# Score bias, score additions, output scaling, row reads and PSUM banks of a windowed-attention and mixture-of-experts kernel: what five edits to its order of work do

## The chip, the cores and the metric

One core of a Trainium2 chip runs the kernel once. The metric is the device time of that execution in microseconds (us), from its launch to its end; lower is better. Five engines work side by side: TensorE (PE in the profile; its weight loads are PEld), VectorE (DVE), ScalarE (ACT), GpSimd (POOL) and SyncE (SP), which issues nearly all DMAs.

## The reference

Input x is 2 x 32 x 32 x 64 float32, 2048 tokens in 32 windows of 8 x 8.

```python
# 1. windowed attention, 8 heads of 32, added to x
t = layernorm(x, eps=1e-6) @ W_prep + b_prep          # q_n, q, k, k_m, v
score = bias + einsum(q_n, pat_n) + einsum(q, k) + einsum(k_m, pat_m)   # per window and head, 64 x 64
score = (score - mean(score)) / sqrt(var(score, ddof=1) + 1e-5)          # along keys
x = x + (score @ v) @ W_fin + b_fin
# 2. 8 experts of 64 -> 256 -> 64, top 2 of a softmax router, added to x
z = layernorm(x, eps=1e-5); logits = z @ Wr + br; top 2, weights renormalised
h = gelu((layernorm(z) * ln_g[e] + ln_b[e]) @ W1[e] + b1[e]);  y = h @ W2[e] + b2[e]
x = x + sum over the top 2 of weight * y
```

`pat_n`, `pat_m` and `bias` are relative tables of 15 x 15 places, gathered by the offset between two tokens.

## The kernel before, in words

**Stages.** Tokens are normalised and turned (XF). TensorE then makes two tables, m (tile TAM) and n (TAN), and multiplies the tokens with windows of them (`pattern`, L563). The m part lies by token and is needed by window, so it goes out to DRAM and comes back: 16 tiles TMG of 256 KB are written (L343, `moved_out`), then, when all 16 have landed, eight reads of 512 KB fill SCN, each with all 128 partitions and two window pairs (L348, `moved_in`). `mixed_keys` (L578) makes the keys Y while the writes run, `pattern("n")` the n part, and `turned` (L588) transposes its 16 tiles; VectorE adds 12 of them into SCN (L1111) and ScalarE with GpSimd the other four (L950, L447). All of these additions wait for all reads.

**The score stage.** It runs in steps t = 0 to 15, one window pair each. At even t TensorE computes the scores of pairs t and t+1 (L616, banks 0 and 1) and the values of t+2 and t+3 (L600). At each t it multiplies scores and values of pair t-1 (`weighted`, L682). Between them VectorE adds PSUM and SCN into SR, one pair at each t (L1279), after the pieces of step t-1. ScalarE copies values (L939) and outputs (OR, L997) and squares even pairs; GpSimd squares odd pairs (L453). SR has three buffers.

**Groups of four pairs, j = 0 to 3.** `at_step(j, lag)` gives the step at which each piece of group j stands: lag 5 sums of squares (`ss`), 6 their transposes (`st`), 7 the variance and inverse root on VectorE (`score_variance`, RSC), 8 the outputs scaled (`scaled_outputs`, L1224, ON), 9 their transposes (`on`), 10 the output matmuls (`y`), 11 residual and moments, and on GpSimd the inverse roots RZ (L461 to L467), 12 `tokens_normalised` (Z2, L1246), 13 transposed tokens (`x2`) and their split in high and low half, 14 router logits (`lg`, L781), 16 gates transposed (`gt`, L794), sent through DRAM by SyncE and read back broadcast (L356, L362).

**The expert stage.** From step LAG = 16 on, u = t - 16 runs over 16 units (4 groups x 4 expert pairs). Per unit TensorE makes four `hidden` products (L704 and L705, banks 0 to 3), ScalarE the GELU (L962), TensorE the `down` product of the unit before (L716, banks 4 and 5), and VectorE the gate (L1196, L1200). The late pieces of groups 1 to 3 stand between units.

**What sets the order.** `make_plan` and `pe_steps` list, in TensorE's own order, which use takes which PSUM bank. `before`, `at_fill` and `at_drain` turn the list into semaphore counts: a use waits until the bank's last use was read. In the late steps `ss`, `st`, `y`, `x2`, `lg`, `gt` and `out` shared bank 6 or 7. Every engine runs its own program in order, so what waits holds up all that is behind it.

**The shift of the bias** b1 (`shift_bias`, L489) is 16 matmuls of 64 x 128 weights with one column, four at each of the steps 1 to 4; VectorE adds the result to b1 at step 4 (L1287).

## Time and profile before

| what | us |
|---|---|
| two runs, median (lowest to highest) | 190.46 (187.81 to 193.11) |
| the profiled execution, its own time | 188.23 |
| its span, first to last instruction | 186.5 |
| outside the span | 1.7 |
| mean granted TensorE clock, share of full | 0.96 |

The profile records one execution; its span is the time between its first and last instruction. Rows of a timeline give the start, the length and, in brackets, how long the engine stood idle before and what released it. The time of a DMA runs from its issue to its landing.

### The profile page before, as it was taken

What the parts mean: (1) busy time and instruction counts of PE and PEld (TensorE: products, weight loads), DVE (VectorE), ACT (ScalarE), POOL (GpSimd) and SP (SyncE); (2) the same over time, 40 slices, a digit from 0 to 9 for tenths busy, and PEclk for the clock granted to TensorE, in tenths of its full rate; (3) what the DMA queues carried; (4) which work ended last, traced back from release to release, by engine and by line L of the source; (5) the groups of instructions that cost most, each with busy time, mean ns of one, the idle gap of its engine ahead of it and who ended that gap; (6) DMA issues with size and microseconds to landing.
All of it is one profiled execution on the core that took longest, in us unless ns stands there. A gap on an engine that the chain in (4) does not pass through costs nothing.

```text
span 186.5 us, 4273 instructions
## 1 busy us (share of the span) xinstructions
PE 161.8 (87%) x1584; PEld 97.1 (52%) x1584; DVE 116.4 (62%) x336; ACT 102.7 (55%) x201; POOL 47.2 (25%) x86
## 2 busy tenths in 40 slices
PE   6999999999959997949757999599899599969992
PEld 6866422336957774835644545445366355515531
DVE  2785687885982358387587056868345942693543
ACT  0665867878352777747363556055675146545540
POOL 5836648000943040362080000007000150000000
PEclk9999999999996999999997999979999879999998
DMA  5959996895000000000001500002600034001600
GB/s 169 241 176 217 319 345 217 300 403 206 2 0 4 4 4 0 4 0 4 5 0 35 192 3 0 4 0 76 181 0 5 0 115 143 0 0 45 210 5 28
DMA packets 11780, 17.06 MB, mean 91 GB/s; under 512 B 2472, under 2 KB 8240, under 8 KB 11632
## 3 DMA queue, kind: packets, MB, share of 16 engines
q1 hardware_dynamic: 11152, 16.51, 27.9%
q10 hardware_dynamic: 608, 0.28, 0.5%
q8 instruction: 13, 0.21, 0.5%
q14 instruction: 7, 0.06, 0.1%
HBM read 12.00 MB, written 4.78 MB: 90 GB/s over the span
## 4 chain that ended last, share of the span: by engine, by line
PE 51%; DVE 21%; DMA 11%; issue 5%; SPq 4%; ACT 3%; POOL 3%; DVEq 0%
PE PS L716 11%; PE PS L704 6%; PE PS L705 6%; DMA SCN<-moved 6%; PE PS L682 3%; PE PS L616 3%; PE PS L588 3%; PE PS L757 3%; PE PS L563 2%; PE PS L770 2%; SPq L343 2%; PE PS L693 2%; DMA moved<-TMG 2%; POOL RS L411 2%; DMA XR<-in_x 2%
## 5 line engine op out<-in xcount | busy, mean ns | idle before, releaser
L962 ACT ACTIVATE HR<-PS,B1P 128x512 f32<-128x512 f32 x64 | 39.7, 691 | 27.4 <-PE PS L705 27.4
L716 PE MATMUL PS<-HR,W2s 128*64 128x512 f32 x128 | 31.1, 609 | 0.0
L704 PE MATMUL PS<-X,W1H 128*128 128x512 f32 x64 | 29.0, 453 | 0.0
L705 PE MATMUL PS<-X,W1L 128*128 128x512 f32 x64 | 27.6, 432 | 0.0
L939 ACT ACTIVATE BV<-PS 64x256 f32<-64x256 f32 x32 | 12.3, 384 | 10.2 <-PE PS L600 9.8
L682 PE MATMUL PS<-BV,SR 128*64 128x66 f32 x256 | 11.0, 227 | 7.2 <-DVE SR L1279 5.3
L1279 DVE TENSOR_TENSOR SR<-PS,SCN 128x512 f32<-128x512 f32 x16 | 10.7, 689 | 10.3 <-PE PS L616 9.8
L716 PEld LDWEIGHTS PS<-HR,W2s 128*64 128x64 f32 x128 | 8.0, 140 | 15.5 <-issue 15.2
L704 PEld LDWEIGHTS PS<-X,W1H 128*128 128x128 f32 x64 | 13.4, 209 | 4.3 <-issue 1.8
L453 POOL TENSOR_TENSOR SQ<-SR 128x512 f32<-128x512 f32 x8 | 8.3, 1041 | 28.0 <-DVE SR L1279 28.0
L705 PEld LDWEIGHTS PS<-X,W1L 128*128 128x128 f32 x64 | 13.5, 211 | 2.6
L682 PEld LDWEIGHTS PS<-BV,SR 128*64 128x64 f32 x256 | 8.8, 137 | 9.6 <-DVE SR L1279 5.8
L461 POOL TENSOR_SCALAR RZ<-MV 128x4 f32<-128x4 f32 x4 | 0.9, 214 | 48.3 <-DVE MV L1043 48.3
L869 ACT ACTIVATE TMG<-PS 128x512 f32<-128x512 f32 x16 | 10.5, 666 | 4.6 <-PE PS L563 4.5
L1256 DVE TENSOR_TENSOR X<-PS,X 64x512 fp32r<-64x512 f32 x4 | 2.8, 694 | 14.4 <-ACT X L969 14.4
L1196 DVE SCALAR_TENSOR_TENSOR GM<-PS,B,GB 128x512 f32<-128x512 f32 x12 | 8.9, 745 | 3.6 <-PE PS L716 3.5
L447 POOL TENSOR_TENSOR SCN<-HOP,SCN 128x512 f32<-128x512 f32 x4 | 6.1, 1560 | 14.4 <-ACT HOP L950 14.4
L616 PE MATMUL PS<-Y,XF 64*64 64x256 f32 x128 | 9.6, 421 | 0.0
L997 ACT ACTIVATE OR<-PS 128x264 f32<-128x264 f32 x16 | 6.2, 390 | 6.0 <-PE PS L682 5.1
L563 PE MATMUL PS<-TAM,XF 64*32 64x512 f32 x128 | 8.8, 635 | 0.7 <-ACT TMG L869 0.4
L563 PE MATMUL PS<-TAN,XF 64*32 64x512 f32 x128 | 8.9, 642 | 0.2
L836 DVE COPY TMG<-PS 128x512 f32<-128x512 f32 x8 | 6.0, 755 | 4.7 <-PE PS L563 4.7
(139 smaller groups left out, 283.5 us busy)
## 6 DMA issues: line engine op xcount, KB each, us to landing
moved<-TMG SPq DMA_DIRECT2D x16, 256.0 KB, 3.5
SCN<-moved SPq DMA_DIRECT2D x8, 512.0 KB, 6.9
GB<-gates SPq DMA_DIRECT2D x32, 128.0 KB, 3.0
W1R<-in_W SPq DMA_DIRECT2D x2, 512.0 KB, 7.1
W1E<-in_W SPq DMA_DIRECT2D x2, 256.0 KB, 5.2
W2s<-in_W SPq DMA_DIRECT2D x1, 512.0 KB, 4.3
out<-XR SPq DMA_DIRECT2D x4, 128.0 KB, 2.5
REL<-in_rel SPq DMA_DIRECT2D x2, 225.0 KB, 5.0
```

The source lines that it names most:

```text
L453: G.tensor_tensor(SQ[:, t, :], SR[t % 3][:, :], SR[t % 3][:, :], ALU.mult).then_inc(sqp_ready, 1)
L563: last = nc.tensor.matmul(PS[before[(kind, 2 * m + r)][0]][32 * u:32 * u + 32, :], XF[rows, :, token], window, start=True, stop=True)
L616: m = nc.tensor.matmul(dst, XF[rows, 2 * (t + a) + b, :], Y[rows, 4 * g:4 * g + 4, t // 2, C * b:C * b + C], start=True, stop=True)
L682: m = nc.tensor.matmul(dst, SR[t % 3][:, (2 * h + b) * C:(2 * h + b) * C + C], BV[t % 4][:, b, h, :, :].rearrange("p g d -> p (g d)"), sta ...
L704: nc.tensor.matmul(ps[:, :], W1H[:, col:col + P], X2[:, j * 512:j * 512 + 512], start=True, stop=False)
L705: end(nc.tensor.matmul(ps[:, :], W1L[:, col:col + P], X2[:, j * 512:j * 512 + 512], start=False, stop=True), "h", n)
L716: m = nc.tensor.matmul(ps[d * C:d * C + C, :], W2s[:, 2 * (2 * ep + d) + c, :], HR[(4 * u + 2 * c + d) % 8][:, :], start=(c == 0), stop=(c ...
L869: return A(dst, src, ACT.Copy)
L939: last = A(BV[tv % 4][g * C:g * C + C, :, :, g, 0:HD].rearrange("p b h d -> p (b h) d"), PS[b][g * C:g * C + C, 0:256].rearrange("p (n d) ...
L962: A(HR[n % 8][:, :], PS[b][:, :], ACT.Gelu, bias=B1P[:, col:col + 1]).then_inc(bank_drained[b], 1)
L1196: V_.scalar_tensor_tensor(out=dst[:, :], in0=PS[b][:, :], scalar=B2[:, ep:ep + 1], in1=GB[:, j % 2, ep, :], op0=ALU.add, op1=ALU.mult).the ...
L1279: V_.tensor_tensor(SR[t % 3][:, :].rearrange("p (h b o) -> p h b o", h=4, b=2), PS[t % 2][:, :].rearrange("p (h b o) -> p h b o", h=4, b=2 ...
```

## The change

1. The 16 matmuls of `shift_bias` stand in one block between `mixed_keys` and `pattern("n")`, the two row halves in turn; VectorE adds them there. Steps 1 to 4 lose them.
2. VectorE adds the scores of pairs t and t+1 together at even t, ahead of the other pieces of step t and step t+1.
3. `scaled_outputs` goes from VectorE to GpSimd; the new `rsc_ready` tells GpSimd that the inverse roots are there. The normalisation Z2 of group 0 goes from VectorE to ScalarE, with a bias RN of two more small operations on GpSimd.
4. SCN is read in 16 DMAs of 256 KB in place of eight of 512 KB. Each fills 32 partitions (tokens 0 to 31 or 32 to 63 of one half g) with four window pairs. The first eight wait for the first eight writes only, and stand in SyncE's order behind all 16 write issues; the others wait for the last eight.
5. In the late steps `st`, `gt` and `out` take bank 7, `lg` bank 7 (6 for group 1) and comes before `y`; `ss` comes after the units' work, and that of group 3 one step earlier; its ScalarE copy moves with it. At step 1 TensorE waits for the addition of tile 13 and issues six 128 x 128 products into bank 3 that nobody reads.

```diff
--- before.py
+++ after.py
@@ -74,6 +74,7 @@
+    plan += [(("b1", r), 4 + r, 1) for r in range(2)]
@@ -85,7 +86,8 @@
-    return 4 * j + lag + (1 if j >= 2 and (7 if j == 2 else 8) <= lag < 16 else 0)
+    return 4 * j + lag + (1 if j >= 2 and (7 if j == 2 else 8) <= lag < 16 else 0) \
+        - (1 if j == 3 and lag == 5 else 0)
@@ -99,9 +101,6 @@
-    if 1 <= t <= 4:
-        s += [(("b1", t - 1, r), 4 + r, 1 if t == 4 else 0) for r in range(2)]
@@ -110,14 +109,14 @@
-    s += late(5, (("ss",), 6))
...
-    return s + late(9, (("on", 1), 7)) + late(13, (("x2",), 6)) + late(10, (("y",), 6)) \
-        + late(6, (("st",), 6)) + late(14, (("lg",), 7)) + late(16, (("gt",), 6)) + late(LAG + 5, (("out",), 6))
+    return s + late(9, (("on", 1), 7)) + late(13, (("x2",), 6)) + late(14, (("lg",), 6 if t == at_step(1, 14) else 7)) \
+        + late(10, (("y",), 6)) + late(5, (("ss",), 6)) + late(6, (("st",), 7)) + late(16, (("gt",), 7)) \
+        + late(LAG + 5, (("out",), 7))
@@ -191,6 +190,8 @@
+        rn_at = cursor[0]
+        cursor[0] += 32
@@ -212,6 +213,7 @@
+        RN = nc.alloc_sbuf_tensor_at("RN", [P, 4], F32, offset=rn_at)
@@ -267,7 +269,7 @@
-        moved_out = sem("moved_out")
+        moved_out = [sem(f"moved_out{half}") for half in range(2)]
@@ -289,6 +291,7 @@
+        rsc_ready = sem("rsc_ready")
@@ -309,7 +312,7 @@
-        N_MOVED = 16 * 8
+        N_MOVED = 16 * 16
@@ -341,12 +344,15 @@
-                             TMG[:, tile, :].rearrange("p (g f) -> p g f", g=2)).then_inc(moved_out, 16)
-            sp.wait_ge(moved_out, 16 * 16)
+                             TMG[:, tile, :].rearrange("p (g f) -> p g f", g=2)).then_inc(moved_out[tile // 8], 16)
...
-            for k in range(NPAIR // 2):
-                sp.dma_start(SCN[:, 2 * k:2 * k + 2, :, :, :].rearrange("p t b h o -> p (t b h o)"),
-                             rows[:, 4 * k:4 * k + 4, :].rearrange("p w f -> p (w f)")).then_inc(moved_in, 16)
+            for half in range(2):
+                sp.wait_ge(moved_out[half], 16 * 8)
+                for k in range(4):
+                    for g in range(2):
+                        lo = C * g + HD * half
+                        sp.dma_start(SCN[lo:lo + HD, 4 * k:4 * k + 4, :, :, :].rearrange("p t b h o -> p (t b h o)"),
+                                     rows[lo:lo + HD, 8 * k:8 * k + 8, :].rearrange("p w f -> p (w f)")).then_inc(moved_in, 16)
@@ -452,6 +458,20 @@
+                    if t != at_step(j, 8):
+                        continue
+                    q0 = (4 * j) % 8
+                    pool.wait_ge(rsc_ready, j + 1)
+                    pool.wait_ge(*drained("o", 4 * j + 3))
+                    if j >= 1:
+                        pool.wait_ge(*filled("on", j - 1, 0))
+                        pool.wait_ge(*filled("on", j - 1, 1))
+                    for q in range(4):
+                        G.tensor_tensor(ON[:, q, :, :, :].rearrange("p w h d -> p h w d"), OR[:, q0 + q, :, :, 0:HD],
+                                        RSC[:, q, :, :].unsqueeze(3).to_broadcast([P, 4, 2, HD]),
+                                        ALU.mult).then_inc(on_ready, 1)
+                        pool.wait_ge(on_ready, 4 * j + q + 1)
+                for j in range(NG):
@@ -459,7 +479,12 @@
-                    G.tensor_tensor(r12, work, NHALF[:, 0:4], ALU.pow).then_inc(rz_ready, 1)
+                    if j:
+                        G.tensor_tensor(r12, work, NHALF[:, 0:4], ALU.pow).then_inc(rz_ready, 1)
+                    else:
+                        step(G.tensor_tensor(r12, work, NHALF[:, 0:4], ALU.pow))
+                        step(G.tensor_scalar(RN[:, :], MV[:, 0:4, 0], -1.0, None, ALU.mult))
+                        G.tensor_tensor(RN[:, :], RN[:, :], r12, ALU.mult).then_inc(rz_ready, 1)
@@ -480,17 +505,19 @@
-            def shift_bias(e, r):
-                rows = slice(C * r, C * r + C)
-                if e == 0:
-                    begin("b1", 0, r)
-                for c in range(2):
-                    m = nc.tensor.matmul(PS[4 + r][:, 2 * e + c:2 * e + c + 1],
-                                         W1E[rows, e * HID + c * P:e * HID + c * P + P],
-                                         LNB[rows, 4 * r + e:4 * r + e + 1], start=True, stop=True)
-                if e == 3:
-                    end(m, "b1", 3, r)
+            def shift_bias():
+                for r in range(2):
+                    begin("b1", r)
+                for e in range(4):
+                    for c in range(2):
+                        for r in range(2):
+                            rows = slice(C * r, C * r + C)
+                            m = nc.tensor.matmul(PS[4 + r][:, 2 * e + c:2 * e + c + 1],
+                                                 W1E[rows, e * HID + c * P:e * HID + c * P + P],
+                                                 LNB[rows, 4 * r + e:4 * r + e + 1], start=True, stop=True)
+                            if (e, c) == (3, 1):
+                                end(m, "b1", r)
@@ -662,6 +689,9 @@
+            pe.wait_ge(w1e_in, 32)
+            pe.wait_ge(lnb_in, 32)
+            shift_bias()
@@ -719,6 +749,10 @@
+                if t == 1:
+                    pe.wait_ge(*drained("s", 13))
+                    for _ in range(6):
+                        nc.tensor.matmul(PS[3][:, 0:P], IDN[:, :], IDN[:, :], start=True, stop=True)
@@ -727,11 +761,6 @@
-                    elif kind == "b1":
-                        if a == 0:
-                            pe.wait_ge(w1e_in, 32)
-                            pe.wait_ge(lnb_in, 32)
-                        shift_bias(a, use[2])
@@ -921,7 +950,8 @@
-            act.wait_ge(moved_out, 16 * 16)
+            for half in range(2):
+                act.wait_ge(moved_out[half], 16 * 8)
@@ -980,6 +1010,22 @@
+            def sums_copied(j):
+                if j >= 1:
+                    act.wait_ge(*filled("st", j - 1))
+                act.wait_ge(*filled("ss", j))
+                b = before[("ss", j)][0]
+                A(SSB[:, :], PS[b][:, :], ACT.Copy).then_inc(bank_drained[b], 1)
+            def tokens_normalised(j):
+                act.wait_ge(rz_ready, 2 * j + 1)
+                for q in range(4):
+                    last = A(Z2[:, q, :, :], twice(XR[:, 4 * j + q, :]), ACT.Identity, scale=RZ[:, 0, j, q:q + 1],
+                             bias=RN[:, q:q + 1])
+                last.then_inc(z2_ready, 1)
@@ -996,13 +1042,8 @@
-                if 5 <= t and (t - 5) % 4 == 0 and (t - 5) // 4 < NG:
-                    j = (t - 5) // 4
-                    if j >= 1:
-                        act.wait_ge(*filled("st", j - 1))
-                    act.wait_ge(*filled("ss", j))
-                    b = before[("ss", j)][0]
-                    A(SSB[:, :], PS[b][:, :], ACT.Copy).then_inc(bank_drained[b], 1)
+                if t in (5, 9, 13):
+                    sums_copied((t - 5) // 4)
@@ -1013,12 +1054,16 @@
-                        act.wait_ge(*drained("b1", 3, 0))
-                        act.wait_ge(*drained("b1", 3, 1))
+                        act.wait_ge(*drained("b1", 0))
+                        act.wait_ge(*drained("b1", 1))
...
+                if t == at_step(0, 12):
+                    tokens_normalised(0)
...
+                if u == 0:
+                    sums_copied(NG - 1)
@@ -1095,7 +1140,13 @@
-            dve.wait_ge(moved_out, 16 * 16)
+            dve.wait_ge(b1_in, 16)
+            for r in range(2):
+                dve.wait_ge(*filled("b1", r))
+                V_.tensor_tensor(B1P[:, 8 * r:8 * r + 8], PS[4 + r][:, 0:8], B1[:, 8 * r:8 * r + 8],
+                                 ALU.add).then_inc(bank_drained[4 + r], 1)
+            for half in range(2):
+                dve.wait_ge(moved_out[half], 16 * 8)
@@ -1120,11 +1171,14 @@
-                for _ in range(3):
+                for n_ in range(3):
...
-                    step(V_.scalar_tensor_tensor(out=y, in0=work, scalar=1.5, in1=y, op0=ALU.add, op1=ALU.mult))
+                    last = V_.scalar_tensor_tensor(out=y, in0=work, scalar=1.5, in1=y, op0=ALU.add, op1=ALU.mult)
+                    if n_ < 2:
+                        step(last)
+                return last
@@ -1142,7 +1196,10 @@
-                    inverse_root(flat(RSC), flat(VB), flat(VA))
+                    if j >= 1:
+                        dve.wait_ge(on_ready, 4 * j)
+                    inverse_root(flat(RSC), flat(VB), flat(VA)).then_inc(rsc_ready, 1)
+                    dve.wait_ge(rsc_ready, j + 1)
@@ -1214,18 +1271,6 @@
-            def scaled_outputs(j):
-                q0 = (4 * j) % 8
-                if j >= 1:
-                    dve.wait_ge(*filled("on", j - 1, 0))
-                    dve.wait_ge(*filled("on", j - 1, 1))
-                for q in range(4):
-                    V_.tensor_tensor(ON[:, q, :, :, :].rearrange("p w h d -> p h w d"),
-                                     OR[:, q0 + q, :, :, 0:HD],
-                                     RSC[:, q, :, :].unsqueeze(3).to_broadcast([P, 4, 2, HD]),
-                                     ALU.mult).then_inc(on_ready, 1)
@@ -1271,21 +1316,15 @@
-                if t < NPAIR:
-                    if t >= 3:
-                        dve.wait_ge(*filled("o", t - 3))
-                        dve.wait_ge(sqp_ready if t % 2 == 0 else sq_ready, (t - 3) // 2 + 1)
-                    dve.wait_ge(*filled("score", t))
-                    V_.tensor_tensor(SR[t % 3][:, :].rearrange("p (h b o) -> p h b o", h=4, b=2),
-                                     PS[t % 2][:, :].rearrange("p (h b o) -> p h b o", h=4, b=2),
-                                     SCN[:, t, :, :, :].rearrange("p b h o -> p h b o"),
-                                     ALU.add).then_inc(bank_drained[t % 2], 1)
-                if t == 4:
-                    dve.wait_ge(b1_in, 16)
-                    for r in range(2):
-                        dve.wait_ge(*filled("b1", 3, r))
-                        V_.tensor_tensor(B1P[:, 8 * r:8 * r + 8], PS[4 + r][:, 0:8], B1[:, 8 * r:8 * r + 8],
-                                         ALU.add).then_inc(bank_drained[4 + r], 1)
+                for tv in (t, t + 1) if t < NPAIR and t % 2 == 0 else ():
+                    if tv >= 3:
+                        dve.wait_ge(*filled("o", tv - 3))
+                        dve.wait_ge(sqp_ready if tv % 2 == 0 else sq_ready, (tv - 3) // 2 + 1)
+                    dve.wait_ge(*filled("score", tv))
+                    V_.tensor_tensor(SR[tv % 3][:, :].rearrange("p (h b o) -> p h b o", h=4, b=2),
+                                     PS[tv % 2][:, :].rearrange("p (h b o) -> p h b o", h=4, b=2),
+                                     SCN[:, tv, :, :, :].rearrange("p b h o -> p h b o"),
+                                     ALU.add).then_inc(bank_drained[tv % 2], 1)
@@ -1294,7 +1333,7 @@
-                    if t == at_step(j, 12):
+                    if j and t == at_step(j, 12):
@@ -1307,9 +1346,6 @@
-                for j in range(NG):
-                    if t == at_step(j, 8):
-                        scaled_outputs(j)
```

## Rows read from the trace of the kernel before

**Rows 1.** the page, first line of part 1: busy us (share of the span) x instructions

```profile
PE 161.8 (87%) x1584; PEld 97.1 (52%) x1584; DVE 116.4 (62%) x336; ACT 102.7 (55%) x201; POOL 47.2 (25%) x86
```

**Rows 2.** the chain of waits in order of time, 28 to 46 us: start, us, what

```profile
28.92 3.43 DMA moved<-TMG
...
35.69 10.45 DMA SCN<-moved
```

**Rows 3.** stretches: length, busy us of each engine, granted clock, DMA share, GB/s

```profile
7.00:9.00 2.00, 2.00 (x26) 1.67 (x25) 1.34 (x8) 1.25 (x5) 1.70 (x4) 1.00 1.02 238
...
14.00:16.00 2.00, 1.77 (x34) 1.04 (x33) 0.24 (x1) 1.48 (x3) 0.59 (x1) 1.00 1.08 223
...
32.00:33.00 1.00, 1.00 (x12) 0.24 (x8) 1.00 (x3) 0.72 (x2) 0.26 (x3) 1.00 0.00 0
...
34.00:44.00 10.00, 9.84 (x156) 3.86 (x156) 8.72 (x15) 7.56 (x14) 0.00 (x0) 1.00 1.01 402
```

**Rows 4.** the page, part 6: DMA issues, count, KB each, median us to landing

```profile
SCN<-moved SPq DMA_DIRECT2D x8, 512.0 KB, 6.9
...
W1R<-in_W SPq DMA_DIRECT2D x2, 512.0 KB, 7.1
...
W1E<-in_W SPq DMA_DIRECT2D x2, 256.0 KB, 5.2
```

**Rows 5.** TensorE's timeline, transposes of the n part, 44 to 53 us

```profile
44.72 1.96 PE L588 MATMUL PS<-IDN,TMG 128*128 128x128 f32 x16
...
47.00 5.43 PE L588 MATMUL PS<-IDN,TMG 128*128 128x128 f32 x48 [0.32 <-DVE SCN L1111]
```

**Rows 6.** the chain, first and last of the four bias shifts

```profile
55.58 0.84 PE PS L489 x8
...
63.60 0.55 PE PS L489 x8
```

**Rows 7.** stretches as in rows 3, two with a lowered clock

```profile
55.00:60.00 5.00, 5.00 (x78) 3.80 (x77) 1.68 (x3) 1.53 (x4) 1.28 (x2) 0.66 0.01 3
...
99.00:104.00 5.00, 4.77 (x18) 2.89 (x20) 2.48 (x14) 2.68 (x5) 0.00 (x0) 0.66 0.25 89
```

**Rows 8.** VectorE's timeline: additions into SCN, inverse root, outputs scaled

```profile
46.16 7.64 DVE L1111 TENSOR_TENSOR SCN<-PS,SCN 128x512 f32<-128x512 f32 x12 [1.35 <-DMA SCN<-moved]
...
68.53 0.19 DVE L1142 TENSOR_TENSOR VB<-PS,VA 128x32 f32<-128x32 f32 x1 [0.19 <-PE PS L748]
...
71.43 0.19 DVE L1127 SCALAR_TENSOR_TENSOR RSC<-VA,RSC 128x32 f32<-128x32 f32 x1
...
72.27 1.42 DVE L1224 TENSOR_TENSOR ON<-OR,RSC 128x256 f32<-128x256 f32 x4
```

**Rows 9.** TensorE's timeline, stalls from step 14 on

```profile
93.43 0.69 PE L682 MATMUL PS<-BV,SR 128*64 128x66 f32 x16 [1.51 <-DVE SR L1279]
...
97.93 0.28 PE L794 MATMUL PS<-IDN,PG 128*32 128x128 f32 x1 [1.79 <-DVE PG L1208]
...
99.23 1.18 PE L693 MATMUL PS<-SQ,ONES 128*32 128x512 f32 x8 [1.02 <-DVE GT L1215]
...
119.04 1.15 PE L770 MATMUL PS<-WF,ONT 128*64 128x64 f32 x32 [2.15 <-DVE VB L1142]
...
132.73 0.63 PE L757 MATMUL PS<-IDN,ON 128*128 128x128 f32 x4 [0.73 <-DVE XR L1265]
...
147.50 0.27 PE L794 MATMUL PS<-IDN,PG 128*32 128x128 f32 x1 [2.24 <-DVE XR L1234]
```

**Rows 10.** GpSimd's timeline: addition, square, first and last of an RZ

```profile
46.61 1.55 POOL L447 TENSOR_TENSOR SCN<-HOP,SCN 128x512 f32<-128x512 f32 x1 [14.24 <-ACT HOP L950]
...
74.37 1.04 POOL L453 TENSOR_TENSOR SQ<-SR 128x512 f32<-128x512 f32 x1 [5.02 <-DVE SR L1279]
...
80.47 0.20 POOL L461 TENSOR_SCALAR RZ<-MV 128x4 f32<-128x4 f32 x1 [1.78 <-DVE MV L1043]
...
83.70 0.20 POOL L467 TENSOR_TENSOR RZ<-RZ 128x4 f32<-128x4 f32 x1
```

## The prediction

> **What bounds the kernel now.** I read the page first: TensorE is busy 87% of the span [rows 1], so most of its work sets the end, and only three things can move the time: work taken off it, its stalls, and its clock. The chain of waits then shows where TensorE is not the bound. The last write to DRAM lands at 32.35 (28.92 + 3.43), and the last read of SCN at 46.14 (35.69 + 10.45) [rows 2]; VectorE begins its additions at 46.16. The stretches show why: the DMA engines carry nothing from 32 to 33, then 402 GB/s at full share for ten us [rows 3]. After that TensorE's own timeline tells the rest.
>
> **Edit 4, the reads in token halves.** What it removes is the gap. The first eight reads no longer wait for the landing. SyncE issues them right behind the last write, so the bytes flow on from about 31.4 (an estimate: nothing moves in 32:33, and the landing at 32.35 comes about 1 us behind the last bytes). The other eight wait for the same landing as now, by which time SyncE is still issuing the first eight, about 0.47 each as its reads now (3.8 for eight); so that wait costs nothing.
>
> What it adds is the shape: 16 DMAs into 32 partitions each. The trace has no such DMA, so I bound the rate. The reads of now use all 128 partitions and reach 402 GB/s. The loads W1E and W1R go to 64 partitions each, in pairs, one half after the other, W1E with the same 256 KB as the new reads [rows 4]. They make up most of 7:9 and 14:16, and there the engines are at full share and move only 238 and 223 GB/s [rows 3]. The new reads alternate between halves g as those pairs do, so I take 230, the nearest rows, with 402 as the other end. 4.19 MB at 230 take 18.2; now, at 402, 10.4. From 44.4 (34.0 + 10.4) to the landing at 46.14 a tail of 1.7 remains. The landing is then at 31.4 + 18.2 + 1.7 = 51.3, which is 5.15 later than now. At 402 it would be at 43.5.
>
> The Trainium skill has a rule for this (SBUF — State Buffer, section "Door 1: The DMA port swizzle" and the one on issuing two DMAs): 32 partitions reach 8 of the 16 ports, about 218 GB/s, and two DMAs on the two halves gained only 6%. By that, 4.19 MB would take some 18.1, and the landing would be an estimate of 51.2; going by this kernel's present 402 it would be 43.5. The rows at 223 and 238 are on its side, and it speaks against this part of the change.
>
> Everything behind the landing shifts with it. Now TensorE has the first four transposes at 46.7, and the other 12 take 5.43 [rows 5]; VectorE needs 7.64 for its 12 additions and is the bound there. This stays so: shift +5.15. But TensorE now stands idle for 2.5 to 4 us ahead of its last 12 transposes, and its clock may fall: at half clock for some 3.5 us it would make about half of the 7.5 tiles it makes now in that time, and VectorE's end with it by about 1.5. I take +0.7 (0 to 1.5).
>
> **Edit 1, the bias shift.** On the chain its four parts took 0.84 and three times 0.55 [rows 6]: -2.5 in the score stage. In the new place it costs TensorE up to 2.2 (four times 0.55), ahead of the first transpose. That lies in the idle time that waiting for SCN makes: 0. If that cover is gone (a landing at 43.5), VectorE's additions wait for TensorE: by my count the first SR then comes 1.6 later than now, in spite of the early landing.
>
> **The six products at step 1.** Now TensorE stands idle 1.87 before the first `weighted`, and from 55 to 60 its granted clock is 0.66 [rows 7], so 5 x 0.34 = 1.7 us of work at full clock are lost, 0.3 of them in the bias shift counted above. The products fill most of the idle time: -1.4 (0 if the clock falls all the same).
>
> **Edit 2, additions in pairs and first.** VectorE's inverse root, 13 small steps from 68.53 to 71.62, and the four scaled outputs, 1.42, stand between additions now [rows 8]. After it they stand behind a pair. TensorE still waits at steps 9 and 13 for the next addition, as the inverse root takes as long as before. Gone is the stall of 1.51 at step 15, where the addition comes behind the logits [rows 9]: both last additions are made at step 14 ahead of them. -1.5.
>
> **Edit 3, outputs scaled on GpSimd.** VectorE loses 1.42 per group, not on the path where its next addition already went first. GpSimd's price for 128 x 256 with strides and a broadcast is not in the trace. Half a square of 128 x 512 is 0.52; an addition with strides took 1.55 for 128 x 512 [rows 10], which I keep whole as the upper end. I take 0.7 with the wait behind each, nearest to the square, the same operation. Queued behind it on GpSimd are squares of odd pairs, not needed for two more steps, and RZ. Group 0: ready at 4 x 0.7 = 2.8 behind the inverse root, while TensorE first has a product, sums of squares and one transpose: 0. Group 1 is the bad one: RZ of group 0 begins when the moments are ready, as the inverse root of group 1 does; it takes 3.4 (80.47 to 83.90), with two more small operations 4.0, against 2.9 for the root. Scaling starts 1.2 behind the root and ends at 4.0. TensorE, released by the addition (0.7), has 0.6 + 1.0 + 0.6 of other work and stands at 2.9: +1.1. Groups 2 and 3 have a whole unit of cover: 0. ScalarE's Z2 of group 0 comes before that transpose is over: 0. With 1.55 each it would be +3.5, +4.7, +0.7 and +2.7, in all +11.6.
>
> **Edit 5, the other banks.** Three stalls of TensorE in the expert stage come from a bank shared with a late reader or from VectorE [rows 9].
> - 1.79 before `gt` of group 0 and 1.02 before `ss` of group 3, which waits for the same bank. Now `ss` goes ahead and fills 1.0 of the wait; I count one wait of 2.1 left: -0.7.
> - 2.15 before `y` of group 2, whose bank 6 is held by `st` until VectorE's variance reads it, behind a router of 2.8. `st` now has bank 7 and comes after: -2.15. VectorE's router, root and gate are then late for `gt` of group 1, by my count +0.9. Sum -1.25.
> - 0.73 before the first `on` of group 3, whose bank waited for `out`: -0.7.
> - 2.24 before `gt` of group 2: `lg` now precedes `y` (1.1 long), so the router starts 1.1 earlier: -1.1.
> - The later `gt` of group 3 keeps its 1.8.
>
> **The clock there.** Stalls of this kind are followed by stretches at a lower grant, as 99:104 at 0.66, which costs 5 x 0.34 = 1.7 [rows 7]. There are three (the others at 120 to 124 and 148 to 151), 4.8 in all. The stalls get shorter but don't go, so I count half: -2.4 (0 to -4.8).
>
> **The sum.** +5.15 + 0.7 - 2.5 - 1.4 - 1.5 + 1.1 - 0.7 - 1.25 - 0.7 - 1.1 - 2.4 = -4.6. The profiled execution took 188.2 (span 186.5 and 1.7 around it), so the forecast is 183.6. The median shown, 190.46, is that of two runs of 187.81 and 193.11; the profiled one is near the lower, and I hold to it. A measurement of this kernel can tell about 2% from no change, here 3.8 us.
>
> **The rivals.**
> - *The reads run at full rate.* For it: alternating DMAs on the two halves could slip against each other. Against it: the W1E and W1R pairs did not, at 238 and 223. The landing is then at 43.5, the bias shift sets the additions at +1.6, and 1.6 - 10.45 = -8.85: 179.4. By the rule on two DMAs in the Trainium skill (SBUF — State Buffer, the section named above) it wouldn't happen. Chance 0.22.
> - *The expert stage gives nothing back.* The waits for the router and for the gates read back from DRAM take the place of those removed, and the clock falls as often. For it: the router stands between `lg` and `gt` whatever the banks. Against: 2.15 and 0.73 are bank waits. Only -2.5 - 1.4 - 1.5 + 1.1 = -4.3 remain beside +5.85: 189.8. Chance 0.20.
> - *Slower: GpSimd is the bound in `on`.* At 1.55 per scaled piece it costs 11.6 in place of 1.1: 194.1. It decides from about 1.2 per piece, where the sum passes 188.2. For it: the addition at 1.55; against: the square's 1.04 for twice the elements. Chance 0.08.
> - That the change doesn't do what it says I don't see; the reads could still wait if SyncE were held up, which its order excludes.
>
> **How the numbers follow.** The forecast has 0.50. Its own range is 180.5 to 187.0: the clock terms (4 us wide) and a rate of 215 to 270. The whole range reaches to the first two rivals, 177.5 to 190.0. Faster by over 2% means under 184.4: 0.33 of the forecast's 0.50, all but 0.01 of the full-rate case, 0.54 in all. Slower by over 2% means over 192.0: 0.06 of the GpSimd case and 0.02 of the second rival, 0.08. Within: 0.38.
>
> **What would show it.** Right: the last read of SCN lands at 50 to 52 with full DMA share at 220 to 250 GB/s and no empty us at 32; the bias shift takes about 2 at 34; no clock under 1 in the ten us behind the first addition; `weighted` of step 15 without a stall; scaled pieces of 0.5 to 0.8 on GpSimd, and a stall of about 1 before the `on` of group 1; no stall before `y` of group 2. Wrong: a landing before 46, scaled pieces over 1.2, or three stretches of low clock in the expert stage as before.

## The result and the profile after

The changed kernel takes 177.99 us (median of 11 runs, 176.5 to 179.76) where the kernel before takes 188.73 (10 runs): a ratio of 0.944, 95% interval 0.940 to 0.949. So it is 5.6% faster. Some executions of every kernel run at a lower mean clock and take longer; as a rule the ratios leave them out, the medians don't. The profiled execution took 176.5, with a span of 174.4; before it was 188.23 and 186.5. I forecast 183.6, or 2.5% faster.

The page of the changed kernel, first TensorE's busy time (before: [rows 1]) and its granted clock in 40 slices of the span:

```profile
PE 157.2 (90%) x1596; PEld 95.7 (55%) x1596; DVE 109.2 (63%) x316; ACT 102.2 (59%) x205; POOL 57.0 (33%) x104
PEclk9999999999999999999699999999999999999999
```

TensorE has 12 more instructions (the six products of step 1 take two each) and is still busy 4.6 us less, since it works at full clock nearly throughout. The one dip, near 85 us, is new.

Cut at two marks, VectorE's first addition SR and TensorE's first `hidden`, the span of 12.1 us less divides so:

| stretch | before | after | change | forecast |
|---|---|---|---|---|
| start to VectorE's first addition SR | 54.10 | 56.71 | +2.6 | +5.85 |
| from there to the first `hidden` | 39.95 | 35.75 | -4.2 | -4.3 |
| from there to the end | 92.45 | 81.94 | -10.5 | -6.15 |

The middle is as forecast; the two ends miss by 3.2 and 4.4, both to the good side. The last stretch before and after, with the columns of [rows 3]:

```profile
94.05:186.50 92.45, 78.41 (x400) 42.66 (x396) 53.06 (x167) 45.26 (x77) 10.14 (x19) 0.94 0.17 53
92.46:174.40 81.94, 73.20 (x400) 39.80 (x396) 51.18 (x163) 43.93 (x78) 14.13 (x26) 1.00 0.19 60
```

TensorE has the same 400 instructions in it. Its busy time falls by 5.2, as the clock is full, and its idle time by 5.3, from 14.0 to 8.7: in all 10.5.

The reads first. The chain of waits, with the start, the length and what it was, where [rows 2] had the landing of all writes ahead of the reads:

```profile
28.01 0.47 SPq L346
28.52 0.50 SPq L354
35.84 12.90 DMA SCN<-moved
48.77 0.70 DVE SCN L1162
```

SyncE issues the first read right behind the last write, and the last one lands at 48.74. The same stretches as in [rows 3], with busy us (and counts) of PE, PEld, DVE, ACT and POOL, the granted clock, the DMA share and GB/s:

```profile
29.00:30.00 1.00, 1.00 (x12) 0.12 (x4) 0.78 (x2) 0.60 (x1) 0.83 (x4) 1.00 1.30 419
32.00:33.00 1.00, 1.00 (x12) 0.24 (x8) 0.92 (x2) 0.81 (x2) 0.22 (x2) 1.00 0.96 246
34.00:44.00 10.00, 9.82 (x156) 5.00 (x160) 6.70 (x13) 6.11 (x11) 0.00 (x0) 1.00 1.02 248
82.00:87.00 5.00, 4.26 (x33) 2.48 (x34) 1.17 (x2) 3.52 (x8) 4.53 (x7) 0.67 0.00 0
120.00:124.00 4.00, 4.00 (x22) 2.38 (x18) 1.48 (x5) 2.14 (x5) 3.52 (x7) 1.00 0.37 131
```

The empty us at 32 is gone, and the reads move 248 GB/s, not 402, at full share of the DMA engines. The Trainium skill (SBUF — State Buffer, "Can I just issue two DMAs to hit both halves?") has two DMAs on the two halves serialise, with 6% gained over one. The trace agrees in the main: 248 is far from 402, and 14% over the 218 GB/s that the same page's section "Door 1: The DMA port swizzle" gives for one half. The last row is where the kernel before had 0.57 of the clock: in the expert stage no low stretch is left.

TensorE's timeline, with start, length, and in brackets the idle time and its releaser. It answers to [rows 5], [rows 6] and [rows 9]:

```profile
34.09 1.95 PE L516 MATMUL PS<-LNB,W1E 64*128 64x1 f32 x32
49.60 5.43 PE L615 MATMUL PS<-IDN,TMG 128*128 128x128 f32 x48 [1.13 <-DVE SCN L1162]
57.50 0.69 PE L712 MATMUL PS<-BV,SR 128*64 128x66 f32 x16 [0.33 <-issue]
82.62 0.69 PE L712 MATMUL PS<-BV,SR 128*64 128x66 f32 x16 [2.56 <-DVE SR L1324]
97.47 0.29 PE L823 MATMUL PS<-IDN,PG 128*32 128x128 f32 x1 [1.91 <-DVE PG L1265]
117.11 0.28 PE L823 MATMUL PS<-IDN,PG 128*32 128x128 f32 x1 [0.37 <-DVE PG L1265]
136.91 0.29 PE L823 MATMUL PS<-IDN,PG 128*32 128x128 f32 x1 [0.67 <-DVE PG L1265]
155.70 0.28 PE L823 MATMUL PS<-IDN,PG 128*32 128x128 f32 x1 [1.83 <-DVE PG L1265]
```

The bias shift takes 1.95 in its new place. The waits for a bank, ahead of `y` of group 2 and the first `on` of group 3, are gone, and every wait left in front of a `gt` is one for the router (PG). The long wait at 82.62 is an old one: 2.55 before.

The scaled outputs on GpSimd, from the costliest groups (busy us, mean ns | idle ahead and its releaser):

```profile
L470 POOL TENSOR_TENSOR ON<-OR,RSC 128x256 f32<-128x256 f32 x16 | 9.9, 617 | 7.1 <-DVE RSC L1178 6.0
```

### The profile page after: what moved, and what is told of

It is laid out like the page before. It is cut to its first block, busy times and chain, and to the rows that moved or that the text cites. A ratio compares the mean times of both kernels' runs of the same rounds, so it can differ in the third digit from the quotient of the medians.

```text
span 174.4 us, 4315 instructions
## 1 busy us (share of the span) xinstructions
PE 157.2 (90%) x1596; PEld 95.7 (55%) x1596; DVE 109.2 (63%) x316; ACT 102.2 (59%) x205; POOL 57.0 (33%) x104
## 4 chain that ended last, share of the span: by engine, by line
PE 57%; DVE 19%; DMA 7%; SPq 6%; issue 4%; POOL 4%; ACT 2%; POOLq 0%; DVEq 0%
PE PS L746 13%; DMA SCN<-moved 7%; PE PS L734 6%; PE PS L735 6%; SPq L354 4%; PE PS L546 4%; PE PS L712 3%; PE PS L615 3%; PE PS L590 3%; PE PS L643 3%; PE PS L786 2%; DVE GM L1253 2%; SPq L346 2%; POOL ON L470 1%; PE PS L842 1%
## 5 line engine op out<-in xcount | busy, mean ns | idle before, releaser
L992 ACT ACTIVATE HR<-PS,B1P 128x512 f32<-128x512 f32 x64 | 38.7, 690 | 22.7 <-PE PS L735 22.4
L734 PE MATMUL PS<-X,W1H 128*128 128x512 f32 x64 | 26.6, 415 | 0.0
L735 PE MATMUL PS<-X,W1L 128*128 128x512 f32 x64 | 25.1, 392 | 0.0
L712 PE MATMUL PS<-BV,SR 128*64 128x66 f32 x256 | 10.4, 226 | 4.2 <-DVE SR L1324 3.9
L734 PEld LDWEIGHTS PS<-X,W1H 128*128 128x128 f32 x64 | 12.1, 189 | 3.1 <-issue 0.8
L735 PEld LDWEIGHTS PS<-X,W1L 128*128 128x128 f32 x64 | 12.1, 189 | 2.1
L470 POOL TENSOR_TENSOR ON<-OR,RSC 128x256 f32<-128x256 f32 x16 | 9.9, 617 | 7.1 <-DVE RSC L1178 6.0
L1253 DVE SCALAR_TENSOR_TENSOR AC<-PS,B,GB 128x512 f32<-128x512 f32 x4 | 3.0, 751 | 10.2 <-DMA GB<-gates 10.2
L1162 DVE TENSOR_TENSOR SCN<-PS,SCN 128x512 f32<-128x512 f32 x12 | 7.5, 685 | 2.3 <-DMA SCN<-moved 2.2
```

The costliest lines, as they stand in the source:

```text
L470: G.tensor_tensor(ON[:, q, :, :, :].rearrange("p w h d -> p h w d"), OR[:, q0 + q, :, :, 0:HD], RSC[:, q, :, :].unsqueeze(3).to_broadcast( ...
L712: m = nc.tensor.matmul(dst, SR[t % 3][:, (2 * h + b) * C:(2 * h + b) * C + C], BV[t % 4][:, b, h, :, :].rearrange("p g d -> p (g d)"), sta ...
L734: nc.tensor.matmul(ps[:, :], W1H[:, col:col + P], X2[:, j * 512:j * 512 + 512], start=True, stop=False)
L735: end(nc.tensor.matmul(ps[:, :], W1L[:, col:col + P], X2[:, j * 512:j * 512 + 512], start=False, stop=True), "h", n)
L992: A(HR[n % 8][:, :], PS[b][:, :], ACT.Gelu, bias=B1P[:, col:col + 1]).then_inc(bank_drained[b], 1)
L1253: V_.scalar_tensor_tensor(out=dst[:, :], in0=PS[b][:, :], scalar=B2[:, ep:ep + 1], in1=GB[:, j % 2, ep, :], op0=ALU.add, op1=ALU.mult).the ...
```

## The experiments

Ratios are to the kernel before, run on the same chip, with 95% intervals; the changed kernel is 0.944 (0.940 to 0.949). The base is the changed kernel unless said otherwise. Some add products that nobody reads, and their edit says so.

### Which edit carries the gain

**old_banks**: edit 5 undone for the late pieces, the rest kept.

```diff
-    return s + late(9, (("on", 1), 7)) + late(13, (("x2",), 6)) + late(14, (("lg",), 6 if t == at_step(1, 14) else 7)) \
-        + late(10, (("y",), 6)) + late(5, (("ss",), 6)) + late(6, (("st",), 7)) + late(16, (("gt",), 7)) \
-        + late(LAG + 5, (("out",), 7))
+    s += late(5, (("ss",), 6))
...
+    return s + late(9, (("on", 1), 7)) + late(13, (("x2",), 6)) + late(10, (("y",), 6)) \
+        + late(6, (("st",), 6)) + late(14, (("lg",), 7)) + late(16, (("gt",), 6)) + late(LAG + 5, (("out",), 6))
```

> The changed kernel with the old banks and order of the late steps. By the terms of the sum the bank edit was worth 3.75 us of stalls. The theory: the stretches of low granted clock in the expert stage come back with the longer stalls (2.15 before y of group 2, 2.2 before gt of group 2), at 1.6 each, so +5.5 to +8.5: 183.5 to 186.5, with two or three stretches of granted clock below 1 behind 95. The rival, that the clock doesn't follow these stalls: +3.75, 181.7, clock at 1.00 throughout.

Measured: 186.43 us, 0.991 (0.986 to 0.997). Nearly all of the gain is gone. TensorE's timeline has the old waits again:

```profile
97.47 0.40 PE L822 MATMUL PS<-IDN,PG 128*32 128x128 f32 x1 [2.89 <-DVE PG L1262]
118.86 1.15 PE L798 MATMUL PS<-WF,ONT 128*64 128x64 f32 x32 [2.15 <-DVE VB L1193]
146.35 0.27 PE L822 MATMUL PS<-IDN,PG 128*32 128x128 f32 x1 [2.24 <-DVE XR L1276]
```

The clock behind each of the three:

```profile
96.00:105.00 9.00, 6.62 (x21) 3.16 (x23) 4.62 (x23) 3.50 (x6) 4.17 (x8) 0.62 0.26 80
118.00:124.00 6.00, 5.11 (x50) 3.03 (x50) 4.87 (x21) 2.54 (x5) 0.00 (x0) 1.00 0.01 3
144.00:152.00 8.00, 5.76 (x29) 3.47 (x28) 5.76 (x21) 3.23 (x6) 3.00 (x6) 1.00 0.13 46
```

The waits from the first `gt` on add up to 11.6 here and 5.2 in the changed kernel. So 6.4 of the 9.4 us between the two profiled spans (183.8 and 174.4) are waits. The other 3.0 go with the clock at 96:105, where 9 x 0.38 makes 3.4. One low stretch came back, not two or three: behind 2.15 and 2.24 of idle time the clock stayed full in this execution, where it fell in the kernel before.

**banks_alone**: the kernel before with edit 5 alone (without its six products at step 1).

```diff
 (on the kernel before)
-    return 4 * j + lag + (1 if j >= 2 and (7 if j == 2 else 8) <= lag < 16 else 0)
+    return 4 * j + lag + (1 if j >= 2 and (7 if j == 2 else 8) <= lag < 16 else 0) \
+        - (1 if j == 3 and lag == 5 else 0)
...
+    return s + late(9, (("on", 1), 7)) + late(13, (("x2",), 6)) + late(14, (("lg",), 6 if t == at_step(1, 14) else 7)) \
+        + late(10, (("y",), 6)) + late(5, (("ss",), 6)) + late(6, (("st",), 7)) + late(16, (("gt",), 7)) \
+        + late(LAG + 5, (("out",), 7))
```

> The kernel before with the edit of the banks and the order of the late steps alone. The theory: the bank edit is the largest part and stands by itself, with stalls of 3.8 and two or three stretches of low clock at 1.6 each gone: 6 to 8.5 faster than before (187.6 for its undisturbed runs), 179 to 181.5. The rival, that it gains only with the earlier additions and the scaling on GpSimd: under 4, 184 or more.

Measured: 177.79, 0.947 (0.936 to 0.958), as fast as all five edits together. The clock line of its page, then TensorE's timeline:

```profile
PEclk9999999999999999999999999999999999999999
```

```profile
56.34 0.69 PE L683 MATMUL PS<-BV,SR 128*64 128x66 f32 x16 [1.86 <-issue]
97.76 0.29 PE L795 MATMUL PS<-IDN,PG 128*32 128x128 f32 x1 [0.79 <-DVE PG L1214]
```

Its span between the two marks, and behind the second:

```profile
55.54:93.88 38.34, 32.16 (x620) 24.02 (x620) 23.49 (x76) 24.24 (x57) 10.90 (x14) 1.00 0.01 3
93.88:175.20 81.32, 73.30 (x400) 39.78 (x396) 52.97 (x167) 44.01 (x77) 10.14 (x19) 1.00 0.18 60
```

Edit 5 gives the last stretch all that it gains. The sum of the other four can't be told from nothing, but by these single profiles it is a sum of gains and losses: with all five edits the first SR comes 1.2 later, the middle is 2.6 shorter (35.75), and the last stretch is 0.6 longer, as the wait ahead of the first `gt` is 1.91 in place of 0.79. And the clock stays full although the idle 1.86 ahead of the first `weighted` is there. That alone makes the middle 1.6 shorter than in the kernel before (39.95).

**banks_bias**: the kernel before with edits 5 and 1.

```diff
 (banks_alone)
+    plan += [(("b1", r), 4 + r, 1) for r in range(2)]
-    if 1 <= t <= 4:
-        s += [(("b1", t - 1, r), 4 + r, 1 if t == 4 else 0) for r in range(2)]
```

> The kernel before with the banks (edit 5) and the bias shift (edit 1) only, full reads, additions and scaling as before. The theory: these two carry the whole gain, and with the reads left as they were it is at least as fast as the changed kernel with full reads: 175 to 176.3. The rival, that pairs of additions or the scaling on GpSimd give something once the bias shift is gone: 177 or more.

Measured: 177.04, 0.942 (0.934 to 0.950), span 175.3 where banks_alone had 175.2. Its clock fell behind the first `weighted` (0.79 over 56:64), that of banks_alone did not, which may cover the gain of the bias shift in this pair of profiles. The medians don't separate them. The 175 to 176.3 expected did not come. Nor is the new place of the bias shift free with full reads: VectorE's first addition into SCN then waits 0.68 for TensorE, and from the last 48 instructions of `mixed_keys` to the first SR it is 27.3, by 26.4 in banks_alone.

**st_on_6**: only `st` back on bank 6.

```diff
-late(6, (("st",), 7))
+late(6, (("st",), 6))
```

> The changed kernel with only st of the expert stage back on bank 6. y comes ahead of it now, so the bank alone should decide little: st of group 3 waits for logits of group 1 to be read, and gt of group 1, on bank 7, for nothing. The theory that sharing bank 6 between st and y cost the 2.15: the y of group 2 now waits for the variance of group 3 again, +1.8 to +2.2, 180. The rival, that it was the order and not the bank: within 0.6 of 178.0.

Measured: 178.67, 0.953 (0.947 to 0.958), 0.7 us over the changed kernel, which is neither of the two expected. TensorE's timeline:

```profile
109.89 0.63 PE L777 MATMUL PS<-IDN,SSB 128*128 128x128 f32 x4 [0.60 <-DVE LG L1210]
115.24 1.15 PE L799 MATMUL PS<-WF,ONT 128*64 128x64 f32 x32 [1.02 <-DVE VB L1196]
```

The wait for the late reader VB is back where it was, but at 1.02, since `st` itself already waits 0.60 for the reader of `lg`. The expected 2.2 at one place was too much: two waits share it.

**lg_after_y**: the router logits behind the output product again.

```diff
-late(14, (("lg",), 6 if t == at_step(1, 14) else 7)) + late(10, (("y",), 6))
+late(10, (("y",), 6)) + late(14, (("lg",), 6 if t == at_step(1, 14) else 7))
```

> The changed kernel with the router's logits behind y again. The theory: the router of group 2 starts 1.1 later and TensorE's wait ahead of its gt grows from 0.67 to 1.8: +1.1, 179.1. The rival, that the order doesn't matter with the banks apart: 178.0 within 0.4.

Measured: 177.63, 0.948 (0.938 to 0.957). The wait ahead of `gt` of group 2 grows by 1.17, the length of one `y`, as I worked out for this step, and the span by 0.9; the medians can't show so little (177.63 is even below the changed kernel).

```profile
137.83 0.28 PE L823 MATMUL PS<-IDN,PG 128*32 128x128 f32 x1 [1.84 <-DVE PG L1265]
```

### What the clock is worth

**before_fill**: the kernel before, with seven products that nobody reads (into bank 0) in each of three waits of TensorE: ahead of `gt` of groups 0 and 2 and `y` of group 2.

```diff
 (on the kernel before)
+                        if a in (0, 2):
+                            pe.wait_ge(*drained("h", 16 * a))
+                            for _ in range(7):
+                                nc.tensor.matmul(PS[0][:, 0:P], IDN[:, :], IDN[:, :], start=True, stop=True)
                         pe.wait_ge(gates_ready, a + 1)
```

> The kernel before, with seven 128 x 128 products that nobody reads (about 1.6 us) in each of the waits ahead of gt of groups 0 and 2 and of y of group 2, into bank 0, which is free then and for which TensorE waits for nothing new. The waits stay, TensorE is no longer idle in them. The theory that idle time in these waits lowers the clock: two or three of the stretches at 99, 120 and 148 go, 2.5 to 4.8 faster than before. The rival, that the low clock doesn't follow these waits: within 1 of before, the stretches still there, and then the bank edit's whole gain is stalls and whatever its time order changed.

Measured: 184.68, 0.982 (0.976 to 0.988): 3.3 us less, by products that do nothing. The stretches that had 0.66 [rows 7], 0.57 and 0.50 before, the latter two first as they were:

```profile
120.00:124.00 4.00, 4.00 (x17) 2.55 (x14) 2.60 (x9) 2.47 (x4) 0.00 (x0) 0.57 0.01 4
148.00:151.00 3.00, 3.00 (x10) 1.87 (x10) 2.94 (x11) 2.07 (x3) 2.10 (x5) 0.50 0.03 5
...
98.00:103.00 5.00, 4.71 (x24) 2.10 (x24) 2.55 (x14) 3.00 (x5) 0.00 (x0) 1.00 0.32 82
118.00:122.00 4.00, 3.97 (x19) 1.93 (x18) 3.30 (x12) 2.54 (x5) 0.00 (x0) 1.00 0.00 0
144.00:148.00 4.00, 3.88 (x17) 1.94 (x17) 3.63 (x15) 2.42 (x4) 2.47 (x5) 1.00 0.04 10
```

Here all three are at full clock; the span is 181.6 in place of 186.5, or 4.9 less. Not all of this is theirs, since a fourth stretch, the one of [rows 7] behind the first `weighted`, is at full clock too, where nothing was filled:

```profile
55.00:60.00 5.00, 4.47 (x98) 3.84 (x98) 2.32 (x4) 2.97 (x8) 1.83 (x2) 1.00 0.02 3
```

From the first `hidden` to the end it is 88.5 in place of 92.45. So the three stretches are worth 4.0, after 0.7 that went to a longer wait ahead of the first `on` of group 3: gross 4.6, near the 4.8 that I counted. The mean granted clock says the same over all executions: 0.962 to 0.998 in six here, four of them at 0.989 and more, and 0.927 to 0.980 in the eleven of the kernel before. So TensorE's idle time in these waits has a part in the low clock. It doesn't fix it: old_banks had two of the same waits at full clock.

**old_banks_fill**: old_banks with seven such products ahead of `gt` of groups 0, 2 and 3.

```diff
 (old_banks)
                         ps = begin("gt", a)
+                        for _ in range(7 if a in (0, 2, 3) else 0):
+                            nc.tensor.matmul(ps[:, 0:P], IDN[:, :], IDN[:, :], start=True, stop=True)
+                        pe.wait_ge(gates_ready, a + 1)
```

> The changed kernel with the old banks (186.4), and TensorE's waits ahead of gt of groups 0, 2 and 3 filled with seven 128 x 128 products each that nobody reads (about 1.6 us of a wait of 1.8 to 2.9). The waits stay as long. The theory: the low clock behind 96 follows TensorE's idle time, so the stretch from 96 to 105 goes and the time is 2.5 to 4 lower, 182.5 to 184. The rival, that the clock doesn't follow these waits: the same 186.4 within 1, with a stretch at 0.5 behind 96 in the profile.

Measured: 188.8, 0.997 (0.991 to 1.002), 2.4 more than old_banks. It is no test of the clock: the products write the bank that `gt` waits for, so at group 2 they stand behind the wait and add their own 1.83. In its profile 96:105 has 0.81 of the clock in place of 0.62.

```profile
146.30 1.83 PE L822 MATMUL PS<-IDN 128*128 128x128 f32 x14 [2.14 <-DVE XR L1278]
```

**no_fill**: the six products of step 1 taken out.

```diff
-                if t == 1:
-                    pe.wait_ge(*drained("s", 13))
-                    for _ in range(6):
-                        nc.tensor.matmul(PS[3][:, 0:P], IDN[:, :], IDN[:, :], start=True, stop=True)
```

> The changed kernel without the six products at step 1. The theory: TensorE then stands idle 1.9 ahead of the first weighted again and its granted clock falls behind it, as from 55 to 60 before: +1.4, 179.4, with a stretch under 1 between 57 and 62. The rival, that the lower clock there came from something else: within 0.5 of 178.0, clock at 1.00.

Measured: 179.07, 0.958 (0.949 to 0.968). The idle time of 1.86 is back, but in the profiled execution the clock doesn't fall, and its span is 174.1:

```profile
56.00:62.00 6.00, 4.65 (x112) 3.88 (x112) 2.98 (x6) 4.41 (x11) 2.08 (x2) 1.00 0.01 3
```

With this idle time the clock fell in two of the profiles ([rows 7] and banks_bias) and held in three (here, in banks_alone and in before_fill). The profiled execution is the fastest of the four, at 176.17 and a mean clock of 0.99; the others took 179.04 to 180.38 at 0.971 to 0.981. Of the changed kernel's twelve executions on record eight had 0.99 or more. So the products may well save some executions 1 us or more; four runs can't show it.

**full_fill**: full_reads (below) with eight products ahead of `weighted` of step 12's pair and six ahead of `gt` of groups 0 and 3, to take away the new dip near 85 us.

```diff
 (full_reads)
                 ps = begin("o", t)
+                for _ in range(8 if t == 12 else 0):
+                    nc.tensor.matmul(ps[:, 0:P], IDN[:, :], IDN[:, :], start=True, stop=True)
```

> The changed kernel with full reads (175.8) and products that nobody reads in three waits: eight ahead of weighted of pair 12 (a wait of 2.56, behind which the clock is at 0.5 from 82 to 86 in each profile but one), six ahead of gt of groups 0 and 3. The theory that idle time lowers the clock: no stretch under 1 between 80 and 90, and 1.0 to 1.7 faster, 174.1 to 174.8. The rival, that it comes regardless: 175.8 within 0.5.

Measured: 175.94, 0.936 (0.928 to 0.944); full_reads had 175.84. The 1.0 to 1.7 expected did not come. The clock over 80:88 rose from 0.79 to 1.00, and a wait for GpSimd's last scaled piece took its place:

```profile
80.00:88.00 8.00, 6.42 (x75) 4.34 (x76) 3.13 (x11) 5.74 (x14) 5.90 (x12) 1.00 0.00 0
```

```profile
85.72 0.66 PE L786 MATMUL PS<-IDN,ON 128*128 128x128 f32 x4 [0.74 <-POOL ON L468]
```

So filling that dip gains nothing here: the work behind it waits for GpSimd instead.

### The reads

**full_reads**: the eight full reads of before, behind all writes.

```diff
             for half in range(2):
                 sp.wait_ge(moved_out[half], 16 * 8)
-                for k in range(4):
-                    for g in range(2):
...
+            for k in range(NPAIR // 2):
+                sp.dma_start(SCN[:, 2 * k:2 * k + 2, :, :, :].rearrange("p t b h o -> p (t b h o)"),
+                             rows[:, 4 * k:4 * k + 4, :].rearrange("p w f -> p (w f)")).then_inc(moved_in, 16)
```

> The changed kernel with SCN read as before: eight reads of 128 partitions and 512 KB, issued when all writes have landed. The theory: reads in token halves move some 250 GB/s and lose more than the earlier start gives. Here the reads flow for about 10.4 us behind the landing of the writes at 31.5 and land at about 45.4 in place of 48.7; TensorE's transposes begin at 46.5 and then bound VectorE's additions, so the first SR comes 0.9 to 1.6 earlier: 176.4 to 177.1 by the changed kernel's 178.0. The rival, that the closed gap is what gives the gain: the landing is 1 to 2 us later than 48.7 and the time 179 to 180.

Measured: 175.84, 0.938 (0.929 to 0.947), the fastest median of all. The interval overlaps that of the changed kernel, but each of its four runs (175.28 to 175.97) is below all twelve executions of the changed kernel on record (the lowest, 176.04, isn't among the eleven of the median). Its stretch of reads, and the start of VectorE's additions:

```profile
34.00:44.00 10.00, 9.84 (x148) 4.79 (x152) 6.88 (x14) 6.03 (x12) 0.00 (x0) 1.00 0.99 385
```

```profile
48.37 7.81 DVE L1160 TENSOR_TENSOR SCN<-PS,SCN 128x512 f32<-128x512 f32 x12 [0.72 <-PE PS L613]
```

The reads land in time, and VectorE waits for TensorE. From the last 48 instructions of `mixed_keys` to the first SR it is 27.3 where the changed kernel takes 28.7: edit 4 costs 1.4 in the profiles, and 2.1 between the medians. So it is a loss, which the sum of the four edits hides.

**g_reads**: 16 reads of 64 partitions each, the halves in turn, behind all writes.

```diff
+            for k in range(NPAIR // 2):
+                for g in range(2):
+                    lo = C * g
+                    sp.dma_start(SCN[lo:lo + C, 2 * k:2 * k + 2, :, :, :].rearrange("p t b h o -> p (t b h o)"),
+                                 rows[lo:lo + C, 4 * k:4 * k + 4, :].rearrange("p w f -> p (w f)")).then_inc(moved_in, 16)
```

> The changed kernel with 16 reads of 256 KB into 64 partitions each (half g alone, two window pairs, 4 KB per partition), issued behind all writes. It tells what makes the reads slow. If it is that one DMA reaches half of the partitions g only: 230 to 260 GB/s between 35 and 45, as with 32 partitions, the landing near 52, and 181 to 182. If it is the 32 partitions or the 8 KB rows: 380 to 400 GB/s, the landing near 46, and 176, as with the full reads.

Measured: 183.15, 0.976 (0.968 to 0.984).

```profile
36.00:46.00 10.00, 9.83 (x154) 4.20 (x156) 7.19 (x14) 5.93 (x11) 0.00 (x0) 1.00 1.02 250
```

```profile
53.57 7.10 PE L615 MATMUL PS<-IDN,TMG 128*128 128x128 f32 x48 [4.38 <-DVE SCN L1162]
```

With 64 partitions the rate is 250, as with 32: what halves it is not the 32 partitions nor the longer rows, which leaves that each DMA goes to one half. (The size of 256 KB isn't varied here; W1R, with 512 KB per DMA [rows 4], makes up most of 14:16, at 223 [rows 3].) The last read lands at 52.71, so the early start of the changed kernel's reads is worth 4.0. Here TensorE stands idle for 4.38, and its 12 transposes take 7.10 in place of 5.43: here the cost for which I had put 0.7 does arise, and is 1.7; behind the 1.13 of the changed kernel it did not.

### The other edits

**bias_back**: edit 1 undone.

```diff
-    plan += [(("b1", r), 4 + r, 1) for r in range(2)]
...
+    if 1 <= t <= 4:
+        s += [(("b1", t - 1, r), 4 + r, 1 if t == 4 else 0) for r in range(2)]
```

> The changed kernel with the bias shift back in steps 1 to 4. The theory: in the new place its 1.95 us lie in the wait for the reads, in the old one they are on TensorE's path: +2.2 (four times 0.55), 180.2. The rival, that the work only moved: within 0.5 of 178.0. A second one, that the longer wait ahead of the last transposes (3.1 us in place of 1.1) lets the clock fall there: granted clock under 1 between 49 and 55, and 181.5 or more.

Measured: 181.08, 0.958 (0.939 to 0.977). The median is 3.1 over the changed kernel, in the direction of the 2.2 expected, but the interval is too wide to confirm the size: the two runs with a mean clock of 0.99 and more took 178.79 and 180.3, the two others 181.86 and 182.1. The clock over 49:55 is 1.00, so the second rival is out.

**single_adds**: edit 2 undone.

```diff
-                for tv in (t, t + 1) if t < NPAIR and t % 2 == 0 else ():
...
+                if t < NPAIR:
+                    if t >= 3:
+                        dve.wait_ge(*filled("o", t - 3))
```

> The changed kernel with one score addition at each t again, at its old place. The theory: the last addition comes behind the logits of group 0 and TensorE waits 1.5 ahead of weighted of step 15: +1.5, 179.5. The rival, that the order of the additions does nothing because the scaling is off VectorE: within 0.5 of 178.0, no stall of over 1 behind 85 other than at gt.

Measured: 177.97, 0.952 (0.943 to 0.960), no slower.

```profile
93.70 0.89 PE L712 MATMUL PS<-BV,SR 128*64 128x66 f32 x16 [1.51 <-DVE SR L1324]
99.18 0.28 PE L823 MATMUL PS<-IDN,PG 128*32 128x128 f32 x1 [0.20 <-DVE PG L1265]
```

The stall of 1.51 is back at step 15, and the wait ahead of the first `gt`, 1.91 with edit 2, is 0.20: as waits go, the additions in pairs only move one of TensorE to where the router ends it. The profiled execution spans 176.1, or 1.7 more, and has a low clock behind the stall (0.72 over 93:99, 6 x 0.28 = 1.7). So edit 2 may save that stretch; the medians, 177.97 and 177.99, don't show it.

**on_dve**: the scaling back on VectorE.

```diff
-                    for q in range(4):
-                        G.tensor_tensor(ON[:, q, :, :, :].rearrange("p w h d -> p h w d"), OR[:, q0 + q, :, :, 0:HD],
...
+                for j in range(NG):
+                    if t == at_step(j, 8):
+                        scaled_outputs(j)
```

> The changed kernel with the outputs scaled on VectorE again, behind both additions of the step. The theory: GpSimd's 2.7 us per group make TensorE wait about 1 us ahead of the second on of group 1, and VectorE's 1.42 are off the path since the additions go first, so this is 0.5 to 1.5 faster than the changed kernel: 176.5 to 177.5. The rival, that taking them off VectorE is worth what it takes there: 1 to 3 us slower, 179 to 181.

Measured: 177.94, 0.948 (0.936 to 0.960). No gain, where 0.5 to 1.5 was expected. Its profile can't settle more, as its clock fell in places that have nothing to do with the scaling, so in the middle of the products that follow the bias shift:

```profile
36.00:40.00 4.00, 4.00 (x50) 2.01 (x58) 1.38 (x4) 0.62 (x2) 0.00 (x0) 0.63 1.03 246
```

**full_on_dve**: the same on top of full_reads.

```diff
 (full_reads)
-                    pool.wait_ge(rsc_ready, j + 1)
...
+                        scaled_outputs(j)
```

> The changed kernel with full reads and the outputs scaled on VectorE: edits 1, 2 and 5 and the fill. The chain of the changed kernel between 79 and 87 runs through GpSimd's RZ (4.0) and its four scaled pieces (2.8) before on of group 1. The theory: without the scaling behind RZ that chain is about 1 shorter, and the gain isn't taken up elsewhere: 174.3 to 175.3. The rival, that VectorE's 1.42 per group is then late ahead of gt of group 0: 175.8 within 0.5, or slower.

Measured: 178.77, 0.945 (0.938 to 0.953). No gain either: its four runs (176.05 to 179.33) are all above the four of full_reads. Two of them had a mean clock of 0.97, and the one with 1.00 took 176.05. So the place on GpSimd doesn't show the cost of 1.1 that I charged; whether it gains something isn't shown.

## Why the prediction was off

- **The clock of the expert stage, "I count half: -2.4".** This step failed. All three low stretches went, and TensorE's busy time behind the first `hidden` fell by 5.2. The price per stretch was right, as before_fill shows (4.6 for the three, by 4.8). What was wrong was the share. The longest waits left ahead of a `gt` are 1.91 and 1.83, much as before, so I took it that the clock would go on falling; it held behind both. Half was a number taken between two ends without a row for it.
- **The reads, +5.15 and +0.7.** These terms were mis-sized too, and this is the largest single miss. Direction and mechanism were right (full share, half the rate), the size was not: +2.6 in all, or 3.2 less. The rate was 248 and not 230, which makes 4.19 MB take 16.9 in place of 18.2: 1.3. The bytes of the reads began earlier than my 31.4. Counting back from the landing, 48.74 - 1.7 - 16.9 = 30.1: another 1.3 (an estimate). SyncE was through with the writes 0.9 sooner, and 29:30 moves 419 GB/s where the kernel before had 338; the row doesn't tell reads from writes, so that reads flow among the last writes is likely but not shown. TensorE's idle time was 1.13 in place of 2.5 to 4, so the clock term of 0.7 was nothing.
- **The banks, -3.75.** Direction and places were right: every bank wait that I named went. Measured by the waits of 0.3 and more from the first `hidden` on, 10.9 came down to 5.5: -5.3. I had left 0.9 ahead of `gt` of group 1 (0.37 came) and 1.1 ahead of that of group 2 (0.67); `gt` of group 0 with `ss` gave 0.9 in place of 0.7; the rest is small waits that I hadn't counted. Waits and clock together make up the -10.5 of the last stretch.
- **The bias shift, -2.5.** Hidden where I put it; 1.95 in place of 2.2.
- **The six products, -1.4.** The profile after agrees (56:60 at 1.00), but three profiles without them hold the clock too. As a typical gain it isn't shown. That the middle came out at -4.2 is in part luck: banks_alone shortens it by 1.6 with neither these products nor any other edit of that stretch.
- **Additions in pairs, -1.5.** The stall went, but single_adds shows that the wait for the router ahead of the first `gt` takes it back. I should have asked what is late next: the router of group 0.
- **Scaling on GpSimd, +1.1.** The durations were right (0.62 for 0.7; RZ with RN 4.0 for 4.0), and `on` of group 1 was late: its eight transpose instructions took 2.35 in place of 1.33, part of it at the low clock of 82:87. But on_dve gains nothing by undoing it. That this chain ends at the same router is my reading; no run shows it.
- **The rivals.** The full-rate reads are out at 248. "The expert stage gives nothing back" is out. GpSimd as the bound is out at 0.62. What happened was the forecast's case with more of it: 178.0 lies under that case's own range and just inside the whole one.

The time is nearest to the first rival's 179.4, but not for its reason. Its two places taken singly: +2.6, not +1.6, at the first SR, and -10.5, not -6.15, behind the first `hidden`.

Open is how much the six products and edits 1, 2 and 3 give, each in a range of about 0 to 3 us that the runs don't narrow, and why the clock held or fell after the same idle time, 1.86 ahead of the first `weighted` or 2.15 and 2.24 in the expert stage.
